# Sums of squares of half heads formed on TensorE, and VectorE's maxima moved ahead of waits, in a fused attention and product-key layer

**Profiler page.** How to read it: one execution, slowest core, us unless ns; L and a number is a source line. 1 busy time by engine, 2 the same in 40 slices (tenths; PEclk the granted TensorE clock), 3 DMA queues, 4 the chain that set the end, 5 groups by cost and what they waited for, 6 DMA issues and landing times.

```text
span 418.3 us, 8369 instructions
## 1 busy us (share of the span) xinstructions
PE 284.7 (68%) x2678; PEld 213.4 (51%) x2683; DVE 327.9 (78%) x1452; ACT 180.9 (43%) x392; POOL 281.9 (67%) x316
## 2 busy tenths in 40 slices
PE   0978787885676877688767877887787664632451
PEld 0655554554455655566555655665566543522340
DVE  2783339367889989998999899989998889999830
ACT  1031335243344555455545554655455445442430
POOL 4575277395838784989498859885978688764410
PEclk9999998686899968966998598759896866665566
DMA  5201000000000001100110011001100110100111
GB/s 115 64 25 27 0 2 2 1 1 2 0 2 13 2 2 19 21 2 1 19 19 0 0 19 19 0 0 19 19 0 0 21 19 2 19 6 15 21 20 25
DMA packets 25361, 5.88 MB, mean 14 GB/s; under 512 B 19444, under 2 KB 24821, under 8 KB 25334
## 3 DMA queue, kind: packets, MB, share of 16 engines
q1 hardware_dynamic: 23988, 4.10, 5.6%
q0 software_dynamic: 512, 1.05, 1.0%
q10 hardware_dynamic: 834, 0.40, 0.4%
HBM read 3.44 MB, written 2.10 MB: 13 GB/s over the span
## 4 chain that ended last, share of the span: by engine, by line
DVE 26%; POOL 25%; PE 22%; issue 12%; ACT 11%; DMA 2%; POOLq 0%; DVEq 0%
POOL q_rs L373 6%; POOL keym L407 5%; ACT ohl L1247 5%; DVE best L643 4%; POOL q L377 4%; PE pT L1052 4%; POOL q_rn L394 3%; PE pB L1032 3%; DVE key L713 2%; DVE ohlb L767 2%; POOL cand L359 2%; ACT y L1327 2%; DVE ohw L759 2%; PE pQ L1065 2%; DMA h_all<-tok_dram,ids_sb 2%
## 5 line engine op out<-in xcount | busy, mean ns | idle before, releaser
L1052 PE MATMUL pT<-ohl,ohw 128*32 128x64 f32 x1024 | 49.6, 373 | 36.9 <-ACT ohl L1247 36.9
L1052 PEld LDWEIGHTS pT<-ohl,ohw 128*32 128x32 f32 x1024 | 44.5, 178 | 41.9 <-issue 28.2
L407 POOL TENSOR_TENSOR keym<-key,keylt 128x1024 f32<-128x1024 f32 x16 | 37.6, 2352 | 34.8 <-DVE keylt L652 34.8
L394 POOL TENSOR_TENSOR q_rn<-q_ss,mhalf_c 128x16 f32<-128x16 f32 x16 | 46.9, 2930 | 5.6 <-DVE q_ss L703 5.6
L1247 ACT ACTIVATE ohl<-ohlb 128x1024 f32<-128x1024 bf16 x32 | 31.9, 1045 | 33.3 <-DVE ohlb L767 33.3
L373 POOL TENSOR_TENSOR q_rs<-q_ss,mhalf_c 128x8 f32<-128x8 f32 x16 | 33.1, 2067 | 10.6 <-DVE q_ss L697 10.6
L377 POOL TENSOR_TENSOR q<-q_r,b_sb 128x512 f32<-128x512 f32 x16 | 23.1, 1444 | 24.1 <-DVE q_r L708 24.1
L1094 PE MATMUL pS<-kb,q_nT 64*128 64x128 f32 x256 | 26.0, 361 | 13.5 <-DVE q_r L708 12.8
L648 DVE MAX8 best<-keym 128x8 f32<-128x64 f32 x256 | 35.1, 209 | 0.0
L643 DVE MAX8 best<-key 128x8 f32<-128x64 f32 x256 | 33.9, 209 | 0.5 <-issue 0.5
L359 POOL TENSOR_TENSOR cand<-rel 128x128 int32<-128x128 int32 (+4 forms) x80 | 32.3, 439 | 1.3
(11 more groups left out here) (205 smaller groups left out, 779.6 us busy)
## 6 DMA issues: line engine op xcount, KB each, us to landing
scratch<-sct SPq DMA_DIRECT2D x64, 16.0 KB, 1.9
wacc<-scratch SPq DMA_DIRECT2D x16, 64.0 KB, 1.8
out_dram<-res SPq DMA_DIRECT2D x16, 64.0 KB, 1.6
wqT_sb<-ffn_wqT_dram ACTq DMA_DIRECT2D x1, 256.0 KB
wx_sb<-wx_dram SPq DMA_DIRECT2D x1, 256.0 KB
h_all<-tok_dram,ids_sb POOLq DMA_INDIRECT x16, 2.6
wout_sb<-woutT_dram SPq DMA_DIRECT2D x1, 256.0 KB
wfxT_sb<-wfxT_dram SPq DMA_DIRECT2D x1, 256.0 KB
```

The source lines that it names most:

```text
L394: G.tensor_tensor(q_rn[:, :], q_ss2[:, :], mhalf_c[:, :], ALU.pow).then_inc(F["rn"], 1)
L407: G.tensor_tensor(keym[:, :, :], key[:, :, :], keylt[:, :, :], ALU.mult).then_inc(S["mask"], 1)
L1052: last = T.matmul(pT[32 * j:32 * j + 32, c * GRP * LO:(c + 1) * GRP * LO], ohw[:, :, first:P:P // GRP], ohl[:, :, first:P:P // GRP].rearra ...
```

**Timings so far.**

| | us |
|---|---|
| median of 3 runs | 418.9 (416.73 to 420.31) |
| the profiled execution | 420.17, its span 418.3 |
| VectorE busy | 327.9 (78% of the span) |
| TensorE busy, matmul | 284.7 (68%) |
| GpSimd busy | 281.9 (67%) |
| ScalarE busy | 180.9 (43%) |

**Task.**

```python
h = tok_weight[x]                                  # 8 x 256 tokens, 128 wide
h = h + attn(layernorm(h))                         # 8 heads, 32 slices for each batch of 256 tokens
hidden = layernorm(h)
# the product-key layer, the part that the change touches:
q = (hidden @ Wq.T + bq).reshape(b, s, H, QD)      # H = 8 heads, QD = 64
q = (q - mean(q)) / sqrt(var(q) + 1e-5) * ln_g + ln_b
q0, q1 = q[..., :32], q[..., 32:]                  # the half heads
s0 = l2norm(q0) @ l2norm(keys0).T                  # 64 scores for each half head
s1 = l2norm(q1) @ l2norm(keys1).T
sc0, ix0 = top_k(s0, 16); sc1, ix1 = top_k(s1, 16)
cs = sc0[..., :, None] + sc1[..., None, :]; ci = ix0[..., :, None] + ix1[..., None, :]
fs, pos = top_k(cs, 16); w = softmax(fs)
out = einsum(gelu(hidden . expert_down[fi]) * w, expert_up[fi])
h = h + out
```

**Change tried.** With r the power -1/2 of a head's variance, x the centred query, g and b the gain and bias of the norm, the sum of squares of a half head of r x g + b is r^2 A + 2 r B + C, with A the sum of (x g)^2, 2 B that of 2 x g b and C that of b^2. TensorE now forms A from the squares that it already sums for the variance (`half_c` is 6 columns wide instead of 2) and 2 B by a product of the tokens with 16 columns (`wgb`) and a bias row. GpSimd puts the three together in four small operations between `q_rs` and `q_1`. ScalarE's square and VectorE's sum of `q_1` are gone; VectorE's clamp stays. The constants are formed once, in the head, from two more small loads. On VectorE the first half of `first_eight` for the even slots is taken at the end of the odd slot, ahead of the wait for `l_rs`; the second half of `second_pairs` in odd slots stands ahead of the wait for `q_rs`; a quarter of `next_eight` stands ahead of the wait for the exponentials; and `clamp_pairs` and `first_pairs` of odd slots come after `query_stats`. On GpSimd, in odd slots, `l_rs` comes ahead of `q_n`.

```diff
+            (g_col[0:DH, :], ln_g.rearrange("o d -> d o")), (g_col[DH:P, :], ln_g.rearrange("o d -> d o"))]
...
+            head_sums = q_ss[:, 0:24].rearrange("p (c x) -> p c x", x=6)
+
+            def half_norms(t0):
+                rs = q_rs[:, :].unsqueeze(2).broadcast_to([P, H, 2])
+                gp.wait_ge(F["rq"], t0 + 1)
+                G.tensor_tensor(q_un[:, :, :].rearrange("p (c j) s -> p c j s", j=2),
+                                head_sums[:, :, 2:6].rearrange("p c (j s) -> p c j s", s=2),
+                                q_rs[:, :].rearrange("p (c j) -> p c j", j=2).unsqueeze(3).broadcast_to([P, 4, 2, 2]),
+                                ALU.mult).then_inc(F["un1"], 1)
+                gp.wait_ge(F["un1"], t0 + 1)
+                G.tensor_tensor(q_un[:, :, :], q_un[:, :, :], q_ss[:, 24:24 + HS].rearrange("p (h s) -> p h s", s=2),
+                                ALU.add).then_inc(F["un2"], 1)
+                gp.wait_ge(F["un2"], t0 + 1)
+                G.tensor_tensor(q_un[:, :, :], q_un[:, :, :], rs, ALU.mult).then_inc(F["un3"], 1)
+                gp.wait_ge(F["un3"], t0 + 1)
+                G.tensor_tensor(q_un[:, :, :], q_un[:, :, :], b_norm[:, :, :], ALU.add).then_inc(F["un4"], 1)
+
             def deviation(t0):
                 gp.wait_ge(F["ss"], t0 + 1)
-                G.tensor_tensor(q_rs[:, :], q_ss[:, :], mhalf_c[:, 0:H], ALU.pow).then_inc(F["rq"], 1)
+                G.tensor_tensor(q_rs[:, :].rearrange("p (c j) -> p c j", j=2), head_sums[:, :, 0:2],
+                                mhalf_c[:, 0:H].rearrange("p (c j) -> p c j", j=2), ALU.pow).then_inc(F["rq"], 1)
 
             def shifted(t0):
...
-            def unit_halves(t0):
-                gp.wait_ge(F["ss2"], t0 + 1)
-                G.tensor_tensor(q_rn[:, :], q_ss2[:, :], mhalf_c[:, :], ALU.pow).then_inc(F["rn"], 1)
+            def unit_powers(t0):
+                gp.wait_ge(F["un"], t0 + 1)
+                G.tensor_tensor(q_rn[:, :], q_ss2[:, :], mhalf_c[:, :],
+                                ALU.pow).then_inc(F["rn"], 1)
+
+            def unit_products(t0):
                 gp.wait_ge(F["rn"], t0 + 1)
+                gp.wait_ge(F["q1"], t0 + 1)
+                gp.wait_ge(F["qnTp"], t0)
                 G.tensor_tensor(q_n[:, :, :], q_1[:, :, :].rearrange("p h (s d) -> p (h s) d", d=HALF),
...
                     deviation(t0)
-                if q_on:
+                    half_norms(t0)
                     shifted(t0)
...
                 if q_on and k == 1:
-                    unit_halves(t0)
+                    unit_powers(t0)
                 if att and k == 0:
                     slice_weights(b)
                 if att and k == 1:
                     token_deviation(b)
+                if q_on and k == 1:
+                    unit_products(t0)
...
             def query_squares(t0, bank=pM):
                 dv.wait_ge(F["ssp"], t0 + 1)
-                V.tensor_scalar(q_ss[:, :], bank[:, 384:384 + H], EPS, None, ALU.add).then_inc(F["ss"], 1)
-
-            def half_squares(t0):
-                dv.wait_ge(F["sq2"], t0 + 1)
-                V.tensor_reduce(q_t2[:, :], q_sq2[:, :, :], AX, ALU.add).then_inc(F["t3"], 1)
-                dv.wait_ge(F["t3"], t0 + 1)
-                V.tensor_scalar(q_ss2[:, :], q_t2[:, :], 1e-24, None, ALU.max).then_inc(F["ss2"], 1)
+                dv.wait_ge(F["un4"], t0)
+                V.tensor_tensor(q_ss[:, :], bank[:, 384:384 + 24 + HS], sums_c[:, :], ALU.add).then_inc(F["ss"], 1)
+
+            def half_norms(t0):
+                dv.wait_ge(F["un4"], t0 + 1)
+                V.tensor_scalar(q_ss2[:, :], q_un[:, :, :].rearrange("p h s -> p (h s)"), 1e-24, None,
+                                ALU.max).then_inc(F["un"], 1)
 
             def query_scaled(t0):
...
+            def ahead_of(i, k):
+                return k == 1 and (i is None or i_loops(i) or 2 <= i < LOOP1)
...
-                if list_on and not (isinstance(i, int) and i == 1 and k == 0):
+                if list_on and k == 0 and ahead_of(None if i_loops(i) else i - 1, 1):
+                    first_eight(k, HS // 2, HS).then_inc(S["first"], 1)
+                elif list_on and not (isinstance(i, int) and i == 1 and k == 0):
                     dv.wait_ge(S["key"], tl + 1)
                     V.memset(spare[:, 0:1], 0.0)
                     first_eight(k, 0, HS).then_inc(S["first"], 1)
...
                     next_eight(k, 0, HS // 2)
+                if pair_on and sc_on and k == 1:
+                    second_pairs(tp, H // 2, H).then_inc(S["wsecond"], 1)
                 if att and k == 0:
                     att_sub(b)
                 if q_on:
                     query_scaled(t0)
+                if att and k == 1 and not sums_first:
+                    att_smax(b)
+                if list_on:
+                    next_eight(k, HS // 2, HS * 3 // 4)
                 if att and k == 0:
                     att_sum(b)
                     att_rsum(b)
                 if att and k == 1 and not sums_first:
-                    att_smax(b)
+                    att_ssum(b)
+                    att_probs(b)
                 if list_on:
-                    next_eight(k, HS // 2, HS).then_inc(S["second"], 1)
+                    next_eight(k, HS * 3 // 4, HS).then_inc(S["second"], 1)
                 if q_on and k == 0:
-                    half_squares(t0)
+                    half_norms(t0)
                 if list_on:
                     dv.wait_ge(S["second"], tl + 1)
                     V.tensor_scalar(base[k][:, :], best[k][:, :, 0].bitcast(I32), -2 ** IDX, None,
                                     ALU.bitwise_and).then_inc(S["base"], 1)
-                if att and k == 1 and not sums_first:
-                    att_ssum(b)
-                if pair_on:
-                    second_pairs(tp, H // 2 if sc_on and k == 1 else 0, H).then_inc(S["wsecond"], 1)
-                if att and k == 1 and not sums_first:
-                    att_probs(b)
+                if pair_on and not (sc_on and k == 1):
+                    second_pairs(tp, 0, H).then_inc(S["wsecond"], 1)
...
                 if q_on and k == 1:
-                    half_squares(t0)
+                    half_norms(t0)
                 if early:
                     weight_sum(kk, tp)
-                if list_on and k == 1:
+                if list_on and k == 1 and not (att and sc_on):
                     clamp_pairs(tl)
-                if list_on and k == 1:
                     first_pairs(tl)
...
                     query_stats(b)
+                if list_on and k == 1 and att and sc_on:
+                    clamp_pairs(tl)
+                    first_pairs(tl)
                 if list_on and k == 1:
                     mark_pairs(tl)
+                if ahead_of(i, k):
+                    dv.wait_ge(S["key"], tl + 2)
+                    V.memset(spare[:, 2:3], 0.0)
+                    first_eight(1 - k, 0, HS // 2)
...
+            V.tensor_tensor(b_two[:, :], b_sb[:, :], b_sb[:, :], ALU.add)
+            V.tensor_tensor(b_sq[:, :], b_sb[:, :], b_sb[:, :], ALU.mult)
+            dv.wait_ge(other_loads, 16 * len(OTHER_LOADS))
+            for n in range(4):
+                V.tensor_tensor(half_c[32 * n:32 * n + 32, 2 + n:3 + n], g_col[32 * n:32 * n + 32, :],
+                                g_col[32 * n:32 * n + 32, :], ALU.mult).then_inc(setup_g, 1)
+            dv.wait_ge(setup_g, 4)
+            V.tensor_tensor(q_1[0:1, :, :], bqg, b_two[0:1, :].unsqueeze(1).broadcast_to([1, H, DH]), ALU.mult)
+            V.tensor_tensor(q_r[:, :, :], wqg[:, :, :], b_two[:, :].unsqueeze(1).broadcast_to([D, H, DH]),
+                            ALU.mult).then_inc(setup_g, 1)
             att_norms(1)
             att_token(1)
+            dv.wait_ge(setup_g, 5)
+            V.tensor_reduce(rows[:, BGB:ROWS], q_1[0:1, :, :].rearrange("p h (s d) -> p (h s) d", d=HALF), AX,
+                            ALU.add).then_inc(setup_t, 1)
+            V.tensor_reduce(b_half[:, :], b_sq[:, :].rearrange("p (s d) -> p s d", d=HALF), AX, ALU.add)
+            V.tensor_reduce(wgb[:, :], q_r[:, :, :].rearrange("p h (s d) -> p (h s) d", d=HALF), AX,
+                            ALU.add).then_inc(setup_g, 1)
+            dv.wait_ge(setup_g, 6)
+            V.tensor_copy(b_norm[:, :, :], b_half[:, :].unsqueeze(1).broadcast_to([P, H, 2]))
+            split(15, BGB, ROWS)
             query_squares(0)
             query_scaled(0)
-            half_squares(0)
+            half_norms(0)
...
-            def query_sums(t0, bank=pM):
+            def query_sums(k, t0, bank=pM):
+                pe.wait_ge(row_parts, 3)
+                pe.wait_ge(F["ss"], t0)
+                T.matmul(bank[:, 408:408 + HS], x2T[k][:, :], wgb[:, :], start=True, stop=False)
+                row_bias(bank[:, 408:408 + HS], BGB, HS)
                 pe.wait_ge(F["sq"], t0 + 1)
-                pe.wait_ge(F["ss"], t0)
                 for c in range(4):
```

(62 more changed lines are left out.)

**After the run.** The edit cost 3.8% of the run time.

The kernel takes 434.4 us (432.97 to 437.44, 4 runs) against 418.9 us before: a ratio of 1.038, 95% interval 1.033 to 1.044. It is slower, where the forecast was 410 us and faster. The profiled execution took 435.0 us, its span is 433.2 us.

A forecast was written before the change was run, and what follows sets the result against it. VectorE, about 90% busy, was taken to bound the steady stretch: at most about 22 us saved, halved to 11, less 2 for the head, gives 9 us and 410 us, in a range from 402 to 417.

The forecast's parts named there:

- The order of VectorE's work and its few waits set the time of the steady stretch: From 100 to 360 us VectorE, about 90% busy against 75 to 79% for GpSimd, was taken to set the time.
- The sum of squares leaves VectorE: On VectorE in the tiles, 16 sums of 687 ns go, 11.0 us, and most of 3.6 us waiting for ScalarE's squares.
- half of all terms: Of at most about 22 us saved on VectorE in the steady stretch, about half, 11 us, was expected to come through.
- Waits of 5.5 and 2.5 us are filled by maxima moved ahead of them: On VectorE, maxima and an earlier l_rs fill the 5.5 us for l_rs, pairs' maxima part of 2.5 us for q_rs.
- GpSimd's four operations hide in its wait for q_r: Ahead of q_1, 0.8 to 1.8 us a tile should mostly hide in a wait of 1.5 us each.
- The strongest other side named in the prediction: Four operations do not hide, 19 us on GpSimd's chain against 11 us off VectorE: about 426 us; slower by over 1%, 0.08.
- The head, 4 us of constants, half of it on the path: In the head VectorE gets two products, two sums and a dozen short operations, some 4 us, costing 2 us.

**Why the prediction was wrong.**

**The main cause.** The change is slower because of its new order of work, VectorE's above all, and not because of the sums. With the sums alone the kernel took 421.8 us (ratio 1.003, 1.000 to 1.007), with the order alone 435.3 us (1.025, 1.021 to 1.030), with the sums and VectorE's order but GpSimd's as before 436.4 us (1.044, 1.037 to 1.052), with everything 434.4 us (1.038, 1.033 to 1.044), against 418.9.

The traces show the way. VectorE's order puts 2.8 us of work by its rows (the clamp of the candidates 0.56, eight maxima of pairs 1.08, eight of keys 1.18) between the token statistics and x, the normalised tokens, to fill a wait of 0.9 us. x came 3.2 us after the residual sum before the change and comes 4.9 us after it now. With the order alone the delay is all VectorE's: what x waits for, GpSimd's l_rs, is ready 2.8 us after the residual sum, and x comes after 5.2 us. In the whole change a part is GpSimd's: it begins l_rs 2.7 to 4.3 us after the residual sum, where it was 1.6 to 1.7, because its 2.9 us power q_rn is still running; with the eight maxima of keys put back behind x, x came no earlier (4.9 us).

All of TensorE's work for the next tile hangs on x, so TensorE idles 1.7 to 3.1 us for it, where it idled some 0.3 us at most. At four of the five borders from an odd slot to an even one between 130 and 350 us it then runs in part at 1.2 GHz: the granted clock is 0.58 to 0.72 from x to q_ss, and the two projections take 1.4 to 2.0 us each in place of 1.2 and 1.0. From x to the variances q_ss it is 6.1 us in place of 4.7, with eight maxima fewer to do meanwhile, and VectorE waits 15.6 us for q_ss between 100 and 370 us. With TensorE's idle time filled by useless matmuls, x to q_ss was 4.7 us again and the kernel took 428.5 us (1.024, 1.016 to 1.032). The low clock is only a part of the loss: with the order alone x to q_ss was about as short as before at four of five borders, and the kernel was slow all the same.

Point by point:

- **The order of VectorE's work and its few waits set the time of the steady stretch, as it is 90% busy there.** The order does matter, but not by VectorE's busy time: an order that fills its waits made the kernel slower. Between two tiles the work goes through several engines: residual sum, statistics, GpSimd's l_rs, x, TensorE's projections, q_ss. Busy time is no guide to what may stand ahead of x in that chain.
- **The sum of squares leaves VectorE, 11.0 us and most of a 3.6 us wait.** It left; the sixteen tiles became 4.6 us shorter with the sums alone (301.4 us from the first key operation to the last, 306.0 before). That is a third of it, where half of all terms had been expected to come through. Part was given back on VectorE itself: the clamp of the sums of squares, which stayed, takes 633 ns on average with the sums alone where it took 198, 16 x 0.435 = 7.0 us in all.
- **Waits of 5.5 and 2.5 us are filled by maxima moved ahead of them.** This is the step that failed. The prediction counted these waits as pure gain, and priced the wait that goes and not what moves behind the maxima: x itself is late, and the maxima that used to fill the wait behind it are gone. The wait for l_rs fell from 5.5 to 1.8 us, the wait for q_ss in even slots rose from 2.6 to 15.6 us, and from the first key operation to the last it is 12.0 us longer than with the sums alone (313.4 for 301.4).
- **GpSimd's four operations hide in its wait for q_r.** With the sums alone they do: 0.93 us a tile, the idle time ahead of q_1 falls from 24.1 to 7.1 us, and the tiles lose nothing. In the whole change they take 1.18 us a tile. The strongest other side named in the prediction, that they would not hide and that GpSimd would bring 426 us, had the direction right by a mechanism that the sums alone do not show.
- **The head, 4 us of constants, half of it on the path: 2 us.** Mis-sized: the first key operation comes 6.6 us later (73.9 us with the sums alone, 67.9 with the order alone). TensorE waits 1.9 us for the constants, the matmuls of the sums begin 2.9 us later (at 53.15 us for 50.23), and then it runs mostly at 1.2 GHz for some 14 us, where it had 2.4 GHz from 52.6 to 61 us:

Busy time and clock in the head, after the change:

```profile
52.90:62.00 9.10, 8.50 (x36) 6.47 (x36) 2.11 (x3) 2.23 (x8) 6.66 (x8) 0.54 0.01 2
62.00:67.30 5.30, 4.95 (x42) 2.63 (x42) 0.00 (x0) 0.76 (x3) 1.03 (x1) 0.50 0.00 0
```

and before:

```profile
52.60:57.00 4.40, 3.48 (x35) 2.73 (x38) 1.55 (x3) 2.69 (x8) 1.93 (x3) 1.00 0.00 0
57.00:61.00 4.00, 3.10 (x45) 2.06 (x33) 1.24 (x6) 0.81 (x3) 3.92 (x3) 1.00 0.01 4
```

- **Open.** What brings the clock down: filling TensorE's 1.9 us in the head with matmuls did not hold it (0.64 and 0.66 in those stretches), and in the tiles the border with 2.94 us of idle time kept 2.4 GHz while three with 1.69 to 1.82 us did not. So it is not the idle time alone. Why each half of VectorE's order costs more than the whole: with the sums, GpSimd's order and VectorE's new order in the middle of the slot only, 443.0 us; at its end only, 439.0 us; both, 434.4 us. The traces suggest that earlier probabilities let the attention's output come in time for the earlier residual sum, and that the pairs behind the statistics give GpSimd time for the candidates; this was not isolated. What GpSimd's order is worth is not settled either: with VectorE's order as before and the sums it made the kernel 1.016 (1.007 to 1.026) of before, where the sums alone were 1.003; taken back from the whole change it gave 1.044 (1.037 to 1.052).

**What to carry to other kernels.**

Before work is moved ahead of a wait, ask what the waiting instruction feeds: if a long chain on other engines hangs on it, work moved ahead delays the chain by all that exceeds the wait, and is missing later, when it could have filled the wait for the chain's end. Here 0.9 us of wait was filled with 2.8 us of work, x came 1.7 us later, and the chain behind it took 1.4 us longer. Look on the other engines' timelines for who makes what that instruction waits for and who idles for its result, and read the clock of what follows.

**What the runs showed of the hardware.**

A short VectorE instruction can take as long as the GpSimd instruction that runs beside it. With the sums and GpSimd's order, x, 0.35 to 0.42 us before, took 0.94 to 1.06 us whenever it started beside GpSimd's q_n, and ended within 0.1 us of it. VectorE, and then GpSimd, of that kernel:

```profile
205.14 0.94 DVE L733 TENSOR_SCALAR x<-h_all,l_mv,l_rs 128x128 f32 x1 [0.87 <-POOL l_rs L416]
```

```profile
204.95 1.05 POOL L427 TENSOR_TENSOR q_n<-q,q_rn 128x512 f32<-128x512 f32 x1
```

q_n ends at 204.95 + 1.05 = 206.00, x at 206.08. In the whole change x took 0.94 us beside q_n at 204.53 us, too. The clamp of the sums of squares beside GpSimd's q_1 is drawn out likewise, in the head of the change from 0.17 to 1.22 us. The Trainium skill, "SBUF — State Buffer", section "Who interferes with whom", says that VectorE in a two-port mode and GpSimd share a pair of ports that one instruction holds to its end, so that the other blocks. These ends agree, though no run shows which mode x ran in. It does not go for every instruction of GpSimd: inside the 2.9 us of the power q_rn, x took 0.34 to 0.35 us.

The granted clock moved the time of this kernel: behind idle time ahead of x, TensorE's granted clock was 0.58 to 0.72 at four of the five borders from an odd slot to an even one, with projections of up to 2.0 us in place of 1.2, and useless matmuls in that time made the kernel about 6 us faster. The idle time does not decide alone: at the fifth border, behind 2.94 us of it, the clock was 1.00, and in the head, with the wait for the constants filled, the clock fell although TensorE had been busy 5.82 of the 6.20 us before.
